# A DLRM interaction kernel: which rounds are added by a transfer, and which queue issues the spreading copies

## The chip, the cores and the metric

One Trainium2 chip, one of its cores. The metric is the device time of one execution in microseconds. The kernel before took 1281.73 us (median of 3 runs, 1281.61 to 1281.95).

## The reference

A batch of 2048 rows has 40 embedding fields of 64 numbers each, looked up by index. Every pair of fields (780 of them) gives one number through its own 64 x 64 matrix, and the 780 numbers with 16 dense ones go through a three-layer perceptron.

```python
e = jnp.stack([tbl_f[ids[:, f]] for f in range(40)], axis=1)      # 2048 x 40 x 64
p = inputs[:, rowidx]                                             # first field of a pair
q = inputs[:, colidx]                                             # second field
z = jnp.einsum('bie,fie,bif->bi', p, param, q)                    # 780 numbers a row
h = jnp.concatenate([z, dense_ctx], axis=1)
h = jnp.maximum(h @ W_top1 + b_top1, 0.0)                         # 796 -> 512
h = jnp.maximum(h @ W_top2 + b_top2, 0.0)                         # 512 -> 256
y = h @ W_top3                                                    # 256 -> 1
```

## The kernel before, in words

The batch is worked off in four quarters of 512 rows. A quarter is 200 jobs, numbered 0 to 199 below. A job contracts one weight matrix (128 x 128, two halves of 64 rows at once on TensorE) with embeddings, which gives u in PSUM (L517 and L519, or L512 and L514 for the one "inner" job of a group), and VectorE multiplies u with other embeddings into prod (L473, L478, L482, L484). Fields come in ten groups G of four. Group G has G rounds of four jobs and then a "cross" and an "inner" job; its first job is START[G] = 2 G G: 0, 2, 8, 18, 32, 50, 72, 98, 128, 162.

The products of a round still have to be added over their partitions. TensorE does this with a matrix of ones (`sum_batch`, L543, into z_ps), 13 jobs after the round's last (`Z_LAG`). A round has four jobs whose products can be added in pairs first. `added_by` decides who does that: for "dma" a transfer issued by GpSimd adds one half of the round's products onto the other (L374, 1 MB, `accum_op=ALU.add`), and TensorE's sum then has 4 matmuls; for "pool" GpSimd adds them itself (L378); for None nobody does, and TensorE takes 8 matmuls. Before the change every third round (i % 3 == 2, i counting the rounds of a quarter) is left to TensorE, but for the second half of quarter 4, where GpSimd adds these. A round added by a transfer is called a folded round.

Embeddings come by gathers of GpSimd (L358, 640 of them), one pair of fields in eight, which TensorE transposes into x_ps (L496). ScalarE copies x_ps to q_sb (L394); x_ps is a single bank, so what TensorE writes there next (another pair, or a layer of the perceptron of the quarter before, L554, L560, L566) waits for that copy. From q_sb four small transfers a pair spread the halves to emb_t, where VectorE reads them (`spread_pair`, L324). Before the change SP issues these, in one queue with the loads of the weight chunks (L310), five jobs' weights each, into three slots. SP works strictly in order: where a spread waits for its copy, the next chunk waits behind it.

The order of work on every engine is written out by job number: `pair_position` says at which job a pair is transposed and copied (in quarters 2 to 4 at -14, -10, -9, -5, 0, 3, 7, 11, 23 and 24 for the first ten, then 12 and 8 jobs ahead of each group), `gather_position` when it is gathered, `h1_position` and its like when a layer runs (first layer from jobs 13, 19, 25 and 31). Every engine walks through the jobs in this order and never passes a wait. ScalarE also copies each finished block of z_ps to z_t (L416); TensorE's first sum of the next block waits for it.

Of the kernel before, what the change touches and what calls it, by code (L numbers as in the profile page):

```python
# [10 lines left out]
ACT = mybir.ActivationFunctionType  # L11
# [3 lines left out]
E = 64  # L15
BATCH = 2048
QUARTERS = 4
QB = BATCH // QUARTERS
# [4 lines left out]
QUADS = FIELDS // 4  # L23
Q = E // 2
# [6 lines left out]
START = []  # L31
# [4 lines left out]
JOBS = len(JOB_LIST)  # L36
# [1 line left out]
END = QUARTERS * JOBS  # L38
CHUNK = 5
CHUNKS = JOBS // CHUNK  # L40
W_SLOTS = 3
NAT_SLOTS = 7
Q_SLOTS = 6
U_SLOTS = 3
# [2 lines left out]
DMA = 16  # L47
# [69 lines left out]
def added_by(t, n):  # L117


    r = ROUND_END.get(n)  # L120
    if r is None:
        return None
    i = [m for m in range(len(ROUNDS)) if ROUNDS[m][1] == 4].index(r)
    if t == 0 and n < START[6] or t == QUARTERS - 1 and n >= JOBS - 10:
        return None
    if i % 3 == 2:
        return "pool" if t == QUARTERS - 1 and n > START[7] else None
    return "dma"


# [60 lines left out]
def build(nc, tables, ids, w_chunks, w1, b1, w2, b2, w3, dense_t, identity, ones_two, ones_four, out):  # L191
    with ExitStack() as ctx:
        def sb(name, shape, dt=F32):
            return ctx.enter_context(nc.sbuf_tensor(name, shape, dt))
# [10 lines left out]
        q_sb = sb("q_sb", [P, Q_SLOTS, QB])  # L205

        emb_t = sb("emb_t", [P, QUADS - 1, 2, QB])
# [2 lines left out]
        z_t = sb("z_t", [P, KT, QB])  # L210
        h1 = sb("h1", [P, H1 // P, QB])
        h2 = sb("h2", [P, H2 // P, QB])
        y_row = sb("y_row", [1, QB])
        w1_sb = sb("w1_sb", [P, KT, H1])
        w2_sb = sb("w2_sb", [P, H1 // P, H2])
        w3_sb = sb("w3_sb", [P, H2 // P])
        b1_sb = sb("b1_sb", [P, H1 // P])
        b2_sb = sb("b2_sb", [P, H2 // P])
        ident = sb("ident", [P, P])
        two = sb("two", [P, 62])  # L220
        four = sb("four", [P, 60])

# [2 lines left out]
        x_ps = ps("x_ps", [P, QB])  # L225
# [9 lines left out]
        spread = [sem(f"spread_{s}") for s in range(Q_SLOTS)]  # L235
        x_ready = sem("x_ready")
        x_taken = sem("x_taken")
        u_ready = sem("u_ready")
        prod_ready = sem("prod_ready")
# [6 lines left out]
        y_copied = sem("y_copied")  # L246
# [50 lines left out]
        def q_slot(t, p):  # L297
            return (t * PAIRS + p) % Q_SLOTS
# [5 lines left out]
        @block.sync  # L304
        def _(sp):
            def load_w(g):
                if g >= W_SLOTS:

                    sp.wait_ge(u_ready, (g - W_SLOTS + 1) * CHUNK)
                sp.dma_start(w_sb[:, g % W_SLOTS, :, :].rearrange("p n m -> p (n m)"), w_chunks[g % CHUNKS]  # L310
                             ).then_inc(w_loaded[g % W_SLOTS], DMA)

            def spread_pair(t, p):
                G, h = divmod(p, 2)
                if G == QUADS - 1:
                    return
                sp.wait_ge(x_taken, x_number["pair", t, p] + 1)
                if t > 0:

                    sp.wait_ge(prod_ready, (t - 1) * JOBS + START[QUADS - 1] + 4 * G + 4)  # L320
                for f in range(2):
                    for half in range(2):
                        rows = 32 * (2 * h + f)
                        sp.dma_start(emb_t[rows:rows + Q, G, half, :],  # L324
                                     q_sb[E * f + Q * half:E * f + Q * half + Q, q_slot(t, p), :]
                                     ).then_inc(spread[q_slot(t, p)], DMA)

            sp.dma_start(ids_sb[:, 0, :], ids[:, 0, :]).then_inc(ids_loaded, DMA)
            sp.dma_start(ident[:], identity).then_inc(consts_loaded, DMA)
            sp.dma_start(two[:], ones_two).then_inc(consts_loaded, DMA)  # L330
            sp.dma_start(four[:], ones_four).then_inc(consts_loaded, DMA)
            for g in range(W_SLOTS):
                load_w(g)
            sp.dma_start(ids_sb[:, 1:, :], ids[:, 1:, :]).then_inc(ids_rest_loaded, DMA)
            for j in range(END):
                for t, p in pairs_at[j]:
                    spread_pair(t, p)
                if j == START[3]:
                    sp.dma_start(w1_sb[:], w1).then_inc(mlp_weights_loaded, DMA)
                    sp.dma_start(w2_sb[:], w2).then_inc(mlp_weights_loaded, DMA)  # L340
                    sp.dma_start(w3_sb[:], w3).then_inc(mlp_weights_loaded, DMA)
                    sp.dma_start(b1_sb[:], b1).then_inc(mlp_weights_loaded, DMA)
                    sp.dma_start(b2_sb[:], b2).then_inc(mlp_weights_loaded, DMA)
                g, at = divmod(j, CHUNK)
                if at == CHUNK - 1 and g + W_SLOTS < QUARTERS * CHUNKS:
                    load_w(g + W_SLOTS)
# [35 lines left out]
        @block.scalar  # L382
        def _(act):
            def load_dense(t):
                act.dma_start(z_t[DENSE_ROW:P, LAST, :], dense_t[:, t * QB:t * QB + QB]).then_inc(dense_loaded, DMA)

            def copy_pair(t, p):
                act.wait_ge(x_ready, x_number["pair", t, p] + 1)
                if t * PAIRS + p >= Q_SLOTS:

                    at, before = divmod(t * PAIRS + p - Q_SLOTS, PAIRS)
                    act.wait_ge(prod_ready, at * JOBS + START[before // 2 + 1])
                    act.wait_ge(spread[q_slot(t, p)], spreads(at, before) * 4 * DMA)
                nc.scalar.activation(q_sb[:, q_slot(t, p), :], x_ps[:], ACT.Copy).then_inc(x_taken, 1)  # L394

            def relu_h1(t, m):
                act.wait_ge(x_ready, x_number["h1", t, m] + 1)
                nc.scalar.activation(h1[:, m, :], x_ps[:], ACT.Relu, bias=b1_sb[:, m:m + 1]).then_inc(x_taken, 1)

            def relu_h2(t, m):  # L400
                act.wait_ge(x_ready, x_number["h2", t, m] + 1)
                nc.scalar.activation(h2[:, m, :], x_ps[:], ACT.Relu, bias=b2_sb[:, m:m + 1]).then_inc(x_taken, 1)

            def copy_y(t):
                act.wait_ge(x_ready, x_number["y", t, 0] + 1)
                if t > 0:
                    act.wait_ge(y_stored, t * DMA)
                nc.scalar.activation(y_row[:], x_ps[0:1, :], ACT.Copy).then_inc(x_taken, 1)
                act.wait_ge(x_taken, x_number["y", t, 0] + 1)
                act.dma_start(out[:, t * QB:t * QB + QB], y_row[:]).then_inc(y_stored, DMA)  # L410

            def copy_z(t, b):
                act.wait_ge(summed, t * NB + b + 1)
                z_block = PLACES[BATCHES[b][0]][0]
                rows = slice(0, DENSE_ROW if z_block == LAST else P)
                nc.scalar.activation(z_t[rows, z_block, :], z_ps[rows, :], ACT.Copy).then_inc(z_copied, 1)  # L416

            load_dense(0)
            for j in range(END):
                for t, p in pairs_at[j]:  # L420
                    copy_pair(t, p)
                for t, m in h1_rest_at[j]:
                    if t == 0 and m == 0:
                        act.wait_ge(mlp_weights_loaded, 5 * DMA)
                    relu_h1(t, m)
                    if m == H1 // P - 1:

                        load_dense(t + 1)
                for t, m in h2_at[j]:
                    relu_h2(t, m)  # L430
                for t in y_at[j]:
                    copy_y(t)
                for t, b in sums_at[j]:
                    if closes(b):
                        copy_z(t, b)
            for j in range(END, END + Z_LAG):
                for t, b in sums_at[j]:
                    if closes(b):
                        copy_z(t, b)
            for m in range(H1 // P):  # L440
                act.wait_ge(tail_ready, m + 1)
                nc.scalar.activation(h1[:, m, :], u_banks[:, m, :], ACT.Relu, bias=b1_sb[:, m:m + 1]
                                     ).then_inc(tail_taken, 1)
            for m in range(H2 // P):
                act.wait_ge(tail_ready, H1 // P + m + 1)
                nc.scalar.activation(h2[:, m, :], u_banks[:, 4 + m, :], ACT.Relu, bias=b2_sb[:, m:m + 1]
                                     ).then_inc(tail_taken, 1)
            act.wait_ge(tail_ready, H1 // P + H2 // P + 1)
            act.wait_ge(y_stored, (QUARTERS - 1) * DMA)
            nc.scalar.activation(y_row[:], x_ps[0:1, :], ACT.Copy).then_inc(y_copied, 1)  # L450
            act.wait_ge(y_copied, 1)
            act.dma_start(out[:, (QUARTERS - 1) * QB:], y_row[:]).then_inc(y_stored, DMA)
            act.wait_ge(y_stored, QUARTERS * DMA)

        @block.vector
# [227 lines left out]
```

## Time and profile before

| what | us |
|---|---|
| median of 3 runs | 1281.73 |
| the profiled execution's own time | 1281.14 |
| its span, first to last instruction | 1279.4 |
| TensorE busy | 1213.6 (95%) |
| VectorE busy | 935.3 (73%) |
| GpSimd busy | 756.9 (59%) |
| ScalarE busy | 84.5 (7%) |
| transfers of GpSimd's queue (gathers and adds), share of 16 DMA engines | 54.7% |
| transfers of SP's queue | 18.4% |

The profile is of one execution. Busy time is what an engine spends on instructions; waits and the issuing of transfers don't count, save on GpSimd, where a gather or an add holds the engine for about 1 us while it is set up. TensorE's matmuls of 32-bit numbers appear as two records each, and several small ones run side by side, so groups are read by the time from one to the next. The DMA share is the mean busy share of the core's 16 DMA engines; it can pass 1 where packets of different queues overlap.

In the profile the kernel's quarters begin at about 29, 342, 644 and 945 us.

### The profile page before, as it was taken

The numbers are of one execution on the slowest core, as the hardware profiler recorded it, in microseconds if no ns is written. First come the engines' busy times: TensorE is split into PE (matmuls) and PEld (weight loads), VectorE is DVE, ScalarE is ACT, GpSimd is POOL, SyncE is SP. The second block draws the span as 40 slices with busy tenths as digits, with TensorE's granted clock in tenths as the row PEclk, the third lists the DMA queues.
The fourth block names the chain that finished last, engine by engine and source line by source line (L and its number), as shares of the span: only waits on it lengthen the run. The fifth ranks groups of instructions, "written<-read, shape, count | busy, mean of one in ns | idle before, by whom it ended". The sixth has DMA issues, their size and how long they took to land.

```text
span 1279.4 us, 15067 instructions
## 1 busy us (share of the span) xinstructions
PE 1213.6 (95%) x6016; PEld 427.6 (33%) x6016; DVE 935.3 (73%) x840; ACT 84.5 (7%) x137; POOL 756.9 (59%) x767
## 2 busy tenths in 40 slices
PE   1379999999999999999999999999999999999999
PEld 0123333333333333333333333333333333333333
DVE  0248888989854688898864578988885568899970
ACT  0000000000100000000010000000011000000001
POOL 6777757577643567776763447777764355773310
PEclk9879999999999999999999999999999999999999
DMA  3244359998955789998995569999995477998840
GB/s 85 61 131 110 84 133 202 217 199 190 226 127 125 162 183 204 205 209 189 221 204 108 126 150 208 206 219 196 203 213 126 109 172 174 214 197 201 187 108 0
DMA packets 74684, 210.56 MB, mean 165 GB/s; under 512 B 20020, under 2 KB 20404, under 8 KB 60536
## 3 DMA queue, kind: packets, MB, share of 16 engines
q0 software_dynamic: 36176, 135.31, 54.7%
q1 hardware_dynamic: 38304, 74.15, 18.4%
q8 instruction: 48, 0.79, 0.2%
q10 hardware_dynamic: 136, 0.14, 0.0%
q14 instruction: 20, 0.16, 0.0%
HBM read 76.35 MB, written 0.01 MB: 60 GB/s over the span
## 4 chain that ended last, share of the span: by engine, by line
PE 85%; POOL 6%; DMA 4%; DVE 2%; issue 2%; DVEq 0%; ACT 0%; POOLq 0%
PE u L517 49%; PE z_ps L543 19%; PE x_ps L554 6%; POOL nat L358 6%; PE x_ps L496 3%; PE u L512 3%; DMA w_sb<-in_w_chunks 2%; DVE prod L473 2%; PE u L554 2%; PE x_ps L560 2%; DMA prod<-prod 1%; PE u L519 1%; PE u L611 1%; PE x_ps L566 0%; POOL prod L378 0%
## 5 line engine op out<-in xcount | busy, mean ns | idle before, releaser
L473 DVE TENSOR_TENSOR prod<-u,emb_t 128x1024 f32<-128x1024 f32 x720 | 835.2, 1218 | 227.9 <-PE u L519 225.3
L517 PE MATMUL u<-q_sb,w_sb 64*128 64x512 f32 x1520 | 735.1, 613 | 3.9 <-DMA w_sb<-in_w_chunks 2.9
L519 PE MATMUL u<-q_sb,w_sb 64*128 64x512 f32 x1520 | 735.5, 614 | 0.0
L358 POOL DMA_INDIRECT nat<-in_tbl,ids_sb x640 | 618.3, 966 | 197.1 <-issue 194.2
L517 PEld LDWEIGHTS u<-q_sb,w_sb 64*128 64x128 f32 x1520 | 262.1, 187 | 415.2 <-issue 248.5
L543 PE MATMUL z_ps<-prod,four 128*32 128x512 f32 x1952 | 272.3, 600 | 2.8 <-DVE prod L484 1.5
L519 PEld LDWEIGHTS u<-q_sb,w_sb 64*128 64x128 f32 x1520 | 262.1, 188 | 0.0
L374 POOL DMA_DIRECT2D prod<-prod x109 | 105.8, 971 | 252.4 <-DVE prod L473 233.8
L543 PEld LDWEIGHTS z_ps<-prod,four 128*32 128x32 f32 x1952 | 52.5, 108 | 171.7 <-issue 97.6
L496 PE MATMUL x_ps<-ident,nat 128*128 128x128 f32 x320 | 55.3, 298 | 56.8 <-DMA nat<-in_tbl,ids_sb 56.8
L394 ACT ACTIVATE q_sb<-x_ps 128x512 f32<-128x512 f32 x80 | 47.8, 598 | 648.6 <-PE x_ps L496 623.5
L554 PE MATMUL x_ps<-z_t,w_sb 128*128 128x512 f32 x168 | 78.5, 607 | 0.0
L478 DVE TENSOR_TENSOR prod<-u,q_sb 128x1024 f32<-128x1024 f32 x40 | 48.7, 1217 | 36.5 <-PE u L519 36.5
L496 PEld LDWEIGHTS x_ps<-ident,nat 128*128 128x128 f32 x320 | 35.3, 146 | 117.9 <-issue 70.8
L482 DVE TENSOR_TENSOR prod<-u,q_sb 64x512 f32<-64x512 f32 x40 | 27.2, 681 | 38.2 <-PE u L514 38.2
L554 PEld LDWEIGHTS x_ps<-z_t,w_sb 128*128 128x128 f32 x168 | 29.9, 189 | 47.6 <-issue 47.6
L378 POOL TENSOR_TENSOR prod<-prod 128x1024 f32<-128x1024 f32 x14 | 32.8, 2362 | 21.3 <-DVE prod L473 21.2
L514 PE MATMUL u<-q_sb,w_sb 64*128 64x512 f32 x80 | 44.9, 641 | 0.0
L512 PE MATMUL u<-q_sb,w_sb 64*128 64x512 f32 x80 | 44.9, 641 | 0.0
L543 PE MATMUL z_ps<-prod,two 128*32 128x512 f32 x240 | 42.4, 605 | 0.0
L416 ACT ACTIVATE z_t<-z_ps 128x512 f32<-128x512 f32 (+1 forms) x28 | 16.7, 597 | 311.3 <-PE z_ps L543 311.3
L484 DVE TENSOR_TENSOR prod<-u,q_sb 64x512 f32<-64x512 f32 x40 | 27.8, 695 | 0.6
(24 smaller groups left out, 136.9 us busy)
## 6 DMA issues: line engine op xcount, KB each, us to landing
prod<-prod POOLq DMA_DIRECT2D x109, 1024.0 KB, 8.4
w_sb<-in_w_chunks SPq DMA_DIRECT2D x160, 320.0 KB
emb_t<-q_sb SPq DMA_DIRECT2D x288, 64.0 KB
nat<-in_tbl,ids_sb POOLq DMA_INDIRECT x640
w_sb<-in_w SPq DMA_DIRECT2D x1, 1792.0 KB, 7.9
w_sb<-in_w SPq DMA_DIRECT2D x1, 512.0 KB, 8.4
ids_sb<-in_ids SPq DMA_DIRECT2D x1, 240.0 KB, 4.4
z_t<-in_dense_t ACTq DMA_DIRECT2D x4, 32.0 KB, 2.0
```

Source lines behind the costliest of these rows:

```text
L358: nc.gpsimd.indirect_dma_start(out=nat[:, g % NAT_SLOTS, b, f, :], out_offset=None, in_=tables[2 * p + f], in_offset=bass.IndirectOffsetOn ...
L374: nc.gpsimd.dma_start(prod[:, low:low + 2, :, :], prod[:, high:high + 2, :, :], accum_op=ALU.add).then_inc(folded[FOLD_DMA[j] % FOLD_SEMS] ...
L394: nc.scalar.activation(q_sb[:, q_slot(t, p), :], x_ps[:], ACT.Copy).then_inc(x_taken, 1)
L473: nc.vector.tensor_tensor(prod[:, slot, :, :], u[:, j % U_SLOTS, :, :], emb_t[:, g, half:half + 1, :].to_broadcast([P, 2, QB]), ALU.mult). ...
L478: nc.vector.tensor_tensor(prod[:, slot, :, :], u[:, j % U_SLOTS, :, :], q_sb[:, s:s + 1, :].to_broadcast([P, 2, QB]), ALU.mult).then_inc(p ...
L496: mm = nc.tensor.transpose(x_ps[:, b * P:b * P + P], nat[:, g % NAT_SLOTS, b, :, :].rearrange("p a e -> p (a e)"), ident[:])
L512: nc.tensor.matmul(u[:, j % U_SLOTS, 1, :], w[0:E, :], q_sb[0:E, q_slot(t, p), :], start=True, stop=True)
L514: nc.tensor.matmul(u[:, j % U_SLOTS, 0, :], w[E:P, :], q_sb[E:P, q_slot(t, p - 1), :], start=True, stop=True).then_inc(u_ready, 1)
L517: nc.tensor.matmul(u[:, j % U_SLOTS, 0, :], w[0:E, :], q_sb[0:E, q_slot(t, p), :], start=True, stop=True)
L519: nc.tensor.matmul(u[:, j % U_SLOTS, 1, :], w[E:P, :], q_sb[E:P, q_slot(t, p), :], start=True, stop=True).then_inc(u_ready, 1)
L543: mm = nc.tensor.matmul(z_ps[32 * a:32 * a + 32, :], pattern, prod[:, PROD_SLOT[t * JOBS + n], a % 2, :], start=(half == 0 and opens(r, a) ...
L554: mm = nc.tensor.matmul(to, w1_sb[:, k, m * P:m * P + P], z_t[:, k, :], start=(k == 0), stop=(k == LAST))
```

## The change

`added_by` gives every round of the first half (n < START[7] = 98) of quarters 2 to 4 to a transfer. That changes 21 rounds, 7 a quarter: those that end at jobs 15, 29, 43, 57, 69, 83 and 95. The spreads are issued by ScalarE, each pair's four right behind its copy. SP loads weights only, and these have four slots; the room for the fourth comes from y_row, which now lies in the first row of h2.

```diff
-W_SLOTS = 3
+W_SLOTS = 4
@@ def added_by(t, n):
     if t == 0 and n < START[6] or t == QUARTERS - 1 and n >= JOBS - 10:
         return None
+    if t > 0 and n < START[7]:
+        return "dma"
     if i % 3 == 2:
-        return "pool" if t == QUARTERS - 1 and n > START[7] else None
+        return "pool" if t == QUARTERS - 1 else None
     return "dma"
@@ build
-        y_row = sb("y_row", [1, QB])
+        y_row = h2[0:1, 0, :]
@@ def _(sp):
-            def spread_pair(t, p):
...
-                        sp.dma_start(emb_t[rows:rows + Q, G, half, :],
...
             for j in range(END):
-                for t, p in pairs_at[j]:
-                    spread_pair(t, p)
@@ def _(act):
+            def spread_pair(t, p):
+                G, h = divmod(p, 2)
+                if G == QUADS - 1:
+                    return
+                act.wait_ge(x_taken, x_number["pair", t, p] + 1)
+                if t > 0:
+                    act.wait_ge(prod_ready, (t - 1) * JOBS + START[QUADS - 1] + 4 * G + 4)
+                for f in range(2):
+                    for half in range(2):
+                        rows = 32 * (2 * h + f)
+                        act.dma_start(emb_t[rows:rows + Q, G, half, :],
+                                     q_sb[E * f + Q * half:E * f + Q * half + Q, q_slot(t, p), :]
+                                     ).then_inc(spread[q_slot(t, p)], DMA)
@@ relu_h2
+                if m == 0 and t > 0:
+                    act.wait_ge(y_stored, t * DMA)
@@ copy_y
-                if t > 0:
-                    act.wait_ge(y_stored, t * DMA)
@@ for j in range(END):
                 for t, p in pairs_at[j]:
                     copy_pair(t, p)
+                    spread_pair(t, p)
@@ tail
+            act.wait_ge(y_stored, (QUARTERS - 1) * DMA)
             for m in range(H2 // P):
...
-            act.wait_ge(y_stored, (QUARTERS - 1) * DMA)
```

TensorE in quarter 2, around the third layer of quarter 1 (L566 before, L569 in the changed file) and the sum of the round that ends at job 43 (z_ps, L543 before, L546 after). Before:

```order
L566 MATMUL x_ps<-h,w_sb 1x512 x2
L517 MATMUL u<-q_sb,w_sb 128x512
L519 MATMUL u<-q_sb,w_sb 128x512
L543 MATMUL z_ps<-prod,four 32x512 x8
L517 MATMUL u<-q_sb,w_sb 128x512
L519 MATMUL u<-q_sb,w_sb 128x512
```

The same place in the changed kernel:

```order
L569 MATMUL x_ps<-h,w_sb 1x512 x2
L520 MATMUL u<-q_sb,w_sb 128x512
L522 MATMUL u<-q_sb,w_sb 128x512
L546 MATMUL z_ps<-prod,four 32x512 x4
L520 MATMUL u<-q_sb,w_sb 128x512
L522 MATMUL u<-q_sb,w_sb 128x512
```

The sum has half its matmuls; everything around it stays where it was.

ScalarE in quarter 2, from the first layer's second output (h, L398 before, L399 after) over the copies of pairs 8 and 9 (q_sb, L394 before, L380 after). Before:

```order
L398 ACTIVATE h<-x_ps,b_sb 128x512 x2
L394 ACTIVATE q_sb<-x_ps 128x512 x2
L398 ACTIVATE h<-x_ps,b_sb 128x512 x2
L385 DMA z_t<-in_dense_t 16x512
L394 ACTIVATE q_sb<-x_ps 128x512 x2
L402 ACTIVATE h<-x_ps,b_sb 128x512
```

The same place in the changed kernel:

```order
L399 ACTIVATE h<-x_ps,b_sb 128x512 x2
L380 ACTIVATE q_sb<-x_ps 128x512
L393 DMA emb_t<-q_sb 32x512 x4
L380 ACTIVATE q_sb<-x_ps 128x512
L393 DMA emb_t<-q_sb 32x512 x4
L399 ACTIVATE h<-x_ps,b_sb 128x512 x2
L371 DMA z_t<-in_dense_t 16x512
```

Four issues stand now behind each copy, and so between the copies of pairs 8 and 9. SP's row, in which the four issues of each of 72 pairs stood between the chunk loads, is left with the chunk loads and the few constant loads.

## Rows read from the trace of the kernel before

**Rows 1.** Page, part 1: busy us (share of the span) xinstructions

```profile
PE 1213.6 (95%) x6016; PEld 427.6 (33%) x6016; DVE 935.3 (73%) x840; ACT 84.5 (7%) x137; POOL 756.9 (59%) x767
```

**Rows 2.** Windows: stretch, its length, busy by engine, clock, DMA share, GB/s

```profile
488.00:500.00 12.00, 12.00 (x68) 4.53 (x62) 9.60 (x10) 1.20 (x2) 9.50 (x10) 1.00 1.01 238
1099.00:1111.00 12.00, 12.00 (x67) 4.32 (x66) 9.62 (x9) 0.60 (x1) 9.14 (x10) 1.00 1.06 239
...
451.00:535.00 84.00, 82.86 (x447) 28.86 (x450) 71.92 (x65) 4.77 (x8) 58.31 (x60) 1.00 0.90 200
...
510.00:643.00 133.00, 132.99 (x716) 45.85 (x714) 118.24 (x106) 7.13 (x12) 94.59 (x98) 1.00 0.93 207
```

**Rows 3.** Waits of TensorE: engine line <- released by: us, times, longest us

```profile
PE u L517 <- DMA w_sb<-in_w_chunks: 2.9, 3, 1.1
...
PE z_ps L543 <- DMA prod<-prod: 1.3, 1, 1.3
```

**Rows 4.** Timeline of TensorE: start us, us, what, [idle before]

```profile
389.12 1.12 PE L554 MATMUL x_ps<-z_t,w_sb 128*128 128x512 f32 x2
...
478.86 0.69 PE L517 MATMUL u<-q_sb,w_sb 64*128 64x512 f32 x1 [1.14 <-DMA w_sb<-in_w_chunks]
...
487.12 1.92 PE L543 MATMUL z_ps<-prod,four 128*32 128x512 f32 x16
488.98 0.69 PE L517 MATMUL u<-q_sb,w_sb 64*128 64x512 f32 x1
...
534.76 1.06 PE L543 MATMUL z_ps<-prod,four 128*32 128x512 f32 x8
535.76 0.69 PE L517 MATMUL u<-q_sb,w_sb 64*128 64x512 f32 x1
...
1185.53 1.07 PE L543 MATMUL z_ps<-prod,four 128*32 128x512 f32 x8
...
1190.16 1.07 PE L543 MATMUL z_ps<-prod,four 128*32 128x512 f32 x8
```

**Rows 5.** Timeline of VectorE, quarter 4

```profile
1193.76 11.41 DVE L473 TENSOR_TENSOR prod<-u,emb_t 128x1024 f32<-128x1024 f32 x10
```

**Rows 6.** Timeline of SP's queue, quarter 2

```profile
385.30 7.38 SPq L324 DMA_DIRECT2D emb_t<-q_sb  x8
...
458.17 10.68 SPq L324 DMA_DIRECT2D emb_t<-q_sb  x8
468.90 8.19 SPq L310 DMA_DIRECT2D w_sb<-in_w_chunks  x3
```

**Rows 7.** DMA queues, 1227 to 1236 us: packets, MB, share of 16 engines

```profile
q0 software_dynamic: 145, 1.05, 57.7%
```

**Rows 8.** Line 374, all 109 adds

```profile
DMA to landing us min/median/max: 7.7/8.4/10.0
```

**Rows 9.** Chain that ended last, 1136 to 1156 us: start, us, what

```profile
1137.05 1.01 POOL prod L374
...
1139.37 13.67 DMA prod<-prod
```

**Rows 10.** Line 374, 1136 to 1138.5 us: the add issued at 1137.05

```profile
DMA to landing us min/median/max: 9.3/9.3/9.3
```

**Rows 11.** Timeline of GpSimd, quarter 2

```profile
449.43 0.96 POOL L374 DMA_DIRECT2D prod<-prod  x1 [3.38 <-DVE prod L473]
...
519.31 0.94 POOL L358 DMA_INDIRECT nat<-in_tbl,ids_sb  x1 [0.31 <-issue]
520.25 1.00 POOL L374 DMA_DIRECT2D prod<-prod  x1
```

**Rows 12.** Line 324, all spreads: duration ns min/median/max, first and last start

```profile
L324 SPq DMA_DIRECT2D emb_t<-q_sb x288: 507/592/3106, 16.7 to 1145.1; - x144
```

**Rows 13.** Timeline of ScalarE, the copies of pairs 8 and 9

```profile
384.67 0.60 ACT L394 ACTIVATE q_sb<-x_ps 128x512 f32<-128x512 f32 x1 [0.96 <-PE x_ps L496]
386.32 0.60 ACT L394 ACTIVATE q_sb<-x_ps 128x512 f32<-128x512 f32 x1 [1.05 <-PE x_ps L496]
```

More of the change, by code:

```diff
@@ L311, in load_w @@
                              ).then_inc(w_loaded[g % W_SLOTS], DMA)
-            def spread_pair(t, p):
[L314 to L317, printed above, removed]
-                if t > 0:
[L320 to L323, printed above, removed]
-                        sp.dma_start(emb_t[rows:rows + Q, G, half, :],
-                                     q_sb[E * f + Q * half:E * f + Q * half + Q, q_slot(t, p), :]
-                                     ).then_inc(spread[q_slot(t, p)], DMA)
             sp.dma_start(ids_sb[:, 0, :], ids[:, 0, :]).then_inc(ids_loaded, DMA)
@@ L405, in copy_y @@
                 act.wait_ge(x_ready, x_number["y", t, 0] + 1)
-                if t > 0:
-                    act.wait_ge(y_stored, t * DMA)
-                nc.scalar.activation(y_row[:], x_ps[0:1, :], ACT.Copy).then_inc(x_taken, 1)
+                nc.scalar.activation(y_row, x_ps[0:1, :], ACT.Copy).then_inc(x_taken, 1)
                 act.wait_ge(x_taken, x_number["y", t, 0] + 1)
-                act.dma_start(out[:, t * QB:t * QB + QB], y_row[:]).then_inc(y_stored, DMA)
+                act.dma_start(out[:, t * QB:t * QB + QB], y_row).then_inc(y_stored, DMA)
             def copy_z(t, b):
@@ L448, in _ @@
             act.wait_ge(tail_ready, H1 // P + H2 // P + 1)
-            act.wait_ge(y_stored, (QUARTERS - 1) * DMA)
-            nc.scalar.activation(y_row[:], x_ps[0:1, :], ACT.Copy).then_inc(y_copied, 1)
+            nc.scalar.activation(y_row, x_ps[0:1, :], ACT.Copy).then_inc(y_copied, 1)
             act.wait_ge(y_copied, 1)
-            act.dma_start(out[:, (QUARTERS - 1) * QB:], y_row[:]).then_inc(y_stored, DMA)
+            act.dma_start(out[:, (QUARTERS - 1) * QB:], y_row).then_inc(y_stored, DMA)
             act.wait_ge(y_stored, QUARTERS * DMA)
```

## The prediction

> **What bounds the kernel now.** I read the page's busy times first: TensorE 95%, VectorE 73% [rows 1]. Then the windows by stage: from 444 us on TensorE is busy through nearly every stretch, while the DMA share goes from 0.90 over the 84 us that this text turns on to 0.93 in the second half of quarter 2 [rows 2]. So TensorE sets the pace, and behind it stand 16 DMA engines that are nearly full. Third, TensorE's own waits: apart from the gathers at the very start, which the change doesn't touch, it loses 2.9 us to late weight chunks and 1.3 us to one transfer-add [rows 3].
>
> **Part 1, the sums.** A round added by a transfer needs 4 matmuls of z_ps where another needs 8 (the trace shows each as two records). The timeline gives the price: from the first z_ps record to the next contraction 488.98 - 487.12 = 1.86 us for 8, and 535.76 - 534.76 = 1.00 us for 4 [rows 4]. Seven rounds of a quarter change sides, those whose last jobs are 15, 29, 43, 57, 69, 83 and 95, so 21 in all: -21 x 0.86 = -18.1 us of TensorE's time. VectorE doesn't take this over: where two folded rounds follow each other late in quarter 4, their sums stand 1190.16 - 1185.53 = 4.63 us apart, and TensorE has no gap there [rows 4]; VectorE, when it never waits, makes ten products in 11.41 us [rows 5], so four in 4.6.
>
> **Part 2, the weight loads.** SP issues the spreads of pairs 12 and 13 as one row of 10.68 us, and only behind it, at 468.90, the chunk that TensorE gets 1.14 us late at 478.86 [rows 4, 6]. It happens once in each of quarters 2 to 4: 2.9 us [rows 3]. With SP free and a fourth slot the load goes out five jobs earlier: -2.9 us.
>
> **Part 3, the DMA engines.** What is bought with DMA time must be there. One transfer-add alone, the last of the kernel, takes 57.7% of 9 us, 5.2 us of all 16 engines [rows 7], and one with nothing before it lands 7.7 us after its issue [rows 8], so 2.5 us of that are fixed. Two that queue behind each other: the first is issued at 1137.05 and lands 9.3 us later, at 1146.3, the second lands 13.67 us after 1139.37, at 1153.0; the second thus took 6.7 us, with weight loads and spreads between its packets [rows 9, 10].
> The place where this is tight is the run of rounds that end at jobs 53, 57, 61, 65, 69, 75, 79, 83, 87, 91, 95, 101 and 105. Before, 9 of these 13 are transfers, now all. In quarter 2 the first is issued at 449.43 and TensorE wants the last at 534.76 [rows 4, 11]: 85.3 us. Less 4 saved sums (3.4) and the chunk's 1.1 this becomes 80.8 us. Needed are 2.5 + 13 x 6.7 = 89.6 us. TensorE is then 8.8 us short in each quarter.
> A second way, by bytes: 200 GB/s over 84 us are 16.8 MB, four more transfers of 1.05 MB make 21.0, and the most that any 12 us here moved is 239 GB/s [rows 2]: 87.9 us, 7.1 short. I take 8 us a quarter, +24 us.
> Bounds: at 5.2 us a transfer, with the other traffic for nothing, 70 us suffice and no stall is left (0). The other end counts shares: 0.90 x 84 = 75.6 us are busy, of which 9.65 transfers (the 9 and some two thirds of the next one, issued before 535) at 5.2 are 50.2, leaving 25.4 for the rest; (25.4 + 67.6)/13 = 7.15 us each, 95.5 us in all, 14.7 short, +44 us. The value I take is nearest to the row of the queued pair.
> What this does to the gain: of the seven sums only those at 15, 29 and 43 stand where the DMA engines have room; the four others and the chunk's wait are saved on an engine that then waits for the transfers anyway. The wait ends up on z_ps, in sum_batch.
>
> **Part 4, ScalarE.** 288 spreads at a median issue time of 592 ns, up to 3106 [rows 12], move behind the copies. Mostly nothing waits: a pair's copy ends before its spreads, and the pairs are 4 or more jobs apart. The tight place is pairs 8 and 9 at jobs 23 and 24, followed by the first layer at 25. The copy of pair 8 ends at 385.27, its four issues take half of 7.38 us, to 389.0, the copy of pair 9 ends at 389.6, and TensorE's first layer, which needs x_ps free, starts at 389.12 [rows 4, 6, 13]: 0.5 to 0.6 us late, three times, about +2 us with the hand-over. Bounds: 0 if issues are short, and at the 1.33 us of the crowded row at 458.17 [rows 6] 2.2 us each, +7.
> Putting y_row into h2 costs nothing: the new wait of relu_h2 is for a store a quarter old, and in the tail for one long landed.
>
> **Sum.** -18.1 - 2.9 + 24 + 2 = +5.0 us on the profiled execution's 1281.14 us; the median of the runs is 0.6 higher. 1281.73 + 5.0 = 1287 us. It breaks even at 6.3 us of stall a quarter.
>
> **Rivals.**
> A, faster: the DMA engines take it. For it: single windows show shares of 1.01 and 1.06 [rows 2], so packets of different queues overlap, and each add has slack before TensorE waits: the one issued at 520.25 lands by the median of 8.4 us at 528.7, its sum stands at 534.76 [rows 4, 8, 11]. Against: 1.06 is the highest, and the queued pair shows 6.7, not 5.2. With a stall of 0 to 2 us a quarter: 1281.7 - 21 + 2 + 3 = 1266 us.
> A rule speaks for A as well. The Trainium skill, page "DMA: Bandwidth & Descriptors", section "Anatomy of one DMA — SWDGE (gpsimd) path", fits a GpSimd transfer as 2.0 us plus its bytes over 436 GB/s. By it a megabyte would occupy the engines for 2.4 us, an estimate from that page, the 13 for 31 us, nothing would queue, and the time would be that of A. By that rule the trace disagrees: an add with nothing beside it holds them for 5.2 us [rows 7].
> B, slower still: ScalarE's sequencer. In the full stretches four issues take 5.3 us [rows 6], and a z copy, which TensorE's next block waits for, or the next pair's copy stands behind them. The stall decides from where eight issues exceed the four jobs (about 5 us) between one block's last sum and the next one's first; priced at 3 us at each of the three quarter boundaries, on top of the forecast: 1287 + 9 = 1296 us. For it: the issue time is longest where the share is highest. Against: SP's row of eight holds its waits for the copies too, so an issue is shorter than that.
> C: GpSimd is late, not the engines. It works 58.3 of the 84 us and has gaps of 0.30 us ahead of gathers [rows 2, 11], some 73 to 76 us in all; four more issues make it about 77 to 80 of 80.8. It fits just, but adds up to 3 us to each add's lateness. That looks the same on TensorE and is inside the numbers of A (upper end) and of the forecast.
>
> **Chances.** Forecast (stall of 4 to 13 us a quarter, 1277 to 1300, most of it slower) 0.60; A 0.28; B 0.10; the rest (the chunk's wait stays, or nothing moves) 0.02. What a measurement can tell from no change is 0.2%, 2.6 us. Faster is A and a small part of the forecast: 0.30; same 0.10; slower 0.60. The range takes in most of A and stops short of the +44: 1266 to 1302.
>
> **What would show it.** In the changed profile: 168 fewer z_ps records of TensorE; the weight wait of 2.9 us gone; a wait of TensorE's z_ps for prod<-prod, from 1.3 us to 20 or more, its pieces between job 65 and 118 of quarters 2 to 4; the share there at 1.0; the median landing of an add well above 8.4 us [rows 8]. Landings that stay under 10 us and a z_ps wait under 5 us make A true. A stall on x_ps or z_ps released by ScalarE of more than 7 us makes B true. The forecast is wrong if the first halves become shorter by more than 4 us each.

## The result, and the profile after

The changed kernel takes 1297.5 us, the median of 4 runs (1296.43 to 1298.51), beside 1281.84 us for the kernel before (1281.61 to 1281.99). The ratio is 1.0121, 95% interval 1.0109 to 1.0133: slower by 15.7 us, where +5.0 was forecast. The profiled execution took 1297.71 us, its span is 1295.8 against 1279.4 us.

The page's busy times and DMA queues of the changed kernel, which answer to [rows 1]:

```profile
span 1295.8 us, 14770 instructions
PE 1200.6 (93%) x5848; PEld 423.4 (33%) x5848; DVE 935.1 (72%) x840; ACT 84.3 (7%) x137; POOL 781.9 (60%) x788
...
q0 software_dynamic: 39200, 157.34, 61.4%
```

TensorE has 168 records fewer (21 x 8) and 13.0 us less work, and still ends 16.4 us later. Its waits, which answer to [rows 3]:

```profile
PE x_ps L499 <- DMA nat<-in_tbl,ids_sb: 59.9, 8, 14.8
PE z_ps L546 <- DMA prod<-prod: 22.2, 15, 3.3
PE z_ps L546 <- DVE prod L476: 3.2, 2, 1.7
PE x_ps L557 <- ACT q_sb L380: 3.0, 3, 1.0
PE z_ps L546 <- DVE prod L481: 2.2, 1, 2.2
```

The row of late weight chunks is gone. In its place stand 15 waits for transfer-adds, and two further rows of z_ps, 5.4 us, are put down to VectorE: these are waits for several things at once of which VectorE's product was the last event in the records, in the same run of rounds (a third such row, 1.5 us late in quarter 4, is in the kernel before too). The landings of the adds (min, median, max; [rows 8] had 7.7/8.4/10.0) and two pieces of the chain of waits in quarter 2 (start, us, what):

```profile
DMA to landing us min/median/max: 7.8/9.4/18.5
...
475.39 13.38 DMA prod<-prod
...
503.87 18.53 DMA prod<-prod
```

The adds run later and later behind each other. The window from the issue of the first add of the crowded run (the round that ends at job 53) to the sum of the last (job 105), called the stretch below, has the DMA engines full, where [rows 2] had a share of 0.90 and 200 GB/s. Windows of the changed kernel: stretch, its length, busy by engine, clock, DMA share, GB/s:

```profile
452.45:541.85 89.40, 81.85 (x409) 28.12 (x408) 73.22 (x66) 4.77 (x8) 64.07 (x65) 0.98 1.02 233
...
80.00:90.00 10.00, 1.89 (x6) 1.22 (x8) 1.20 (x1) 0.60 (x1) 7.55 (x9) 0.65 0.83 297
...
832.00:834.00 2.00, 2.00 (x8) 0.81 (x6) 0.72 (x1) 0.00 (x0) 0.00 (x0) 0.52 1.04 270
834.00:836.00 2.00, 2.00 (x12) 0.67 (x8) 1.96 (x3) 0.00 (x0) 0.97 (x1) 1.00 0.99 231
```

**Where the 16.4 us of the span are.** The two traces, lined up by TensorE's instructions:

| place | us | read from |
|---|---|---|
| start of quarter 1 | +3.6 | gathers behind the perceptron's weights |
| sums at jobs 15 and 29, six in all | -5.2 | 6 x 0.86 |
| the stretch, rounds 53 to 105 | +15.4 | 89.4, 91.9, 89.6 us against 85.3, 85.2, 85.0 |
| first layer, three times | +3.2 | ScalarE's issues ahead of a copy |
| the rest | -0.6 | the remainder |

The second was in the forecast, the stretch and the first layer with another size; the first was not in it. At the start, SP no longer waits for the spreads of a pair before it issues the 2.3 MB of the perceptron's weights. SP's queue in the changed kernel, and TensorE's wait behind it:

```profile
80.34 0.43 SPq L325 DMA_DIRECT2D w_sb<-in_w  x1
...
88.11 1.12 PE L499 MATMUL x_ps<-ident,nat 128*128 128x128 f32 x4 [8.18 <-DMA nat<-in_tbl,ids_sb]
```

and the same two, with the window, in the kernel before:

```profile
88.93 0.58 SPq L339 DMA_DIRECT2D w_sb<-in_w  x1
...
84.70 1.12 PE L496 MATMUL x_ps<-ident,nat 128*128 128x128 f32 x4 [4.81 <-DMA nat<-in_tbl,ids_sb]
...
80.00:90.00 10.00, 5.30 (x16) 2.63 (x18) 2.89 (x4) 0.60 (x1) 7.56 (x9) 0.66 0.35 87
```

The weights leave 8.6 us earlier, and the gathers that TensorE is waiting for at that moment share the engines with them: a share of 0.83 at 297 GB/s instead of 0.35 at 87. Nobody needs these weights before the first layer, which in the kernel before starts at 359.94 us, in quarter 2.

### The profile page after: what moved, and what is told of

Same layout as the page of the kernel before. It is cut to its first block, busy times and chain, and to the rows that moved or that the text cites. A ratio compares the mean times of both kernels' runs of the same rounds, so it can differ in the third digit from the quotient of the medians.

```text
span 1295.8 us, 14770 instructions
## 1 busy us (share of the span) xinstructions
PE 1200.6 (93%) x5848; PEld 423.4 (33%) x5848; DVE 935.1 (72%) x840; ACT 84.3 (7%) x137; POOL 781.9 (60%) x788
## 3 DMA queue, kind: packets, MB, share of 16 engines
q0 software_dynamic: 39200, 157.34, 61.4%
## 4 chain that ended last, share of the span: by engine, by line
PE 75%; DMA 9%; POOL 8%; DVE 3%; issue 3%; ACTq 1%; ACT 0%; DVEq 0%; POOLq 0%
PE u L520 43%; PE z_ps L546 16%; DMA prod<-prod 9%; POOL nat L344 7%; PE x_ps L557 6%; PE x_ps L499 3%; DVE prod L476 3%; PE u L515 2%; PE u L557 2%; PE x_ps L563 2%; ACTq L393 1%; PE u L522 1%; POOL prod L360 1%; PE u L614 1%; DMA nat<-in_tbl,ids_sb 0%
## 5 line engine op out<-in xcount | busy, mean ns | idle before, releaser
L546 PE MATMUL z_ps<-prod,four 128*32 128x512 f32 x1784 | 255.4, 603 | 29.1 <-DMA prod<-prod 22.2
L360 POOL DMA_DIRECT2D prod<-prod x130 | 127.0, 977 | 243.3 <-DVE prod L476 239.4
L546 PEld LDWEIGHTS z_ps<-prod,four 128*32 128x32 f32 x1784 | 47.7, 108 | 186.2 <-issue 89.1
L380 ACT ACTIVATE q_sb<-x_ps 128x512 f32<-128x512 f32 x80 | 47.8, 597 | 667.8 <-PE x_ps L499 549.8
L546 PE MATMUL z_ps<-prod,two 128*32 128x512 f32 x240 | 42.4, 605 | 0.0
```

What stands on the lines that cost most here:

```text
L360: nc.gpsimd.dma_start(prod[:, low:low + 2, :, :], prod[:, high:high + 2, :, :], accum_op=ALU.add).then_inc(folded[FOLD_DMA[j] % FOLD_SEMS] ...
L546: mm = nc.tensor.matmul(z_ps[32 * a:32 * a + 32, :], pattern, prod[:, PROD_SLOT[t * JOBS + n], a % 2, :], start=(half == 0 and opens(r, a) ...
```

## The experiments

All were timed beside the kernel before (medians of 1281.8 to 1282.7 us). The order of the argument: the first three take the change apart, the half-size adds and half-size weights test what the stall is, the next five look for how many adds the engines bear, and the last two ask what the queue change is needed for.

**The adds alone.** The kernel before, with only the adding rule changed:

```diff
+    if t > 0 and n < START[7]:
+        return "dma"
     if i % 3 == 2:
-        return "pool" if t == QUARTERS - 1 and n > START[7] else None
+        return "pool" if t == QUARTERS - 1 else None
```

> The kernel before with the 21 more transfer-adds alone; spreads stay with SP, three slots. Theory (the DMA engines are full between job 53 and 118): the stall on z_ps is there without the moved spreads. 1281.8 - 5.2 (the six sums at jobs 15 and 29) + 15 (the crowded stretch as the changed kernel shows it) = 1291 to 1292; the wait for the weight chunk is swallowed by the stall or adds up to 3. Rival (the loss comes from the moved queues): 1281.8 - 18 = 1264.

Measured 1300.2 us, ratio 1.0137 (1.012 to 1.0154), 8 us above the theory. TensorE's waits, the longest one of quarter 2, and the window:

```profile
PE u L519 <- DMA w_sb<-in_w_chunks: 24.5, 10, 4.9
PE z_ps L545 <- DMA prod<-prod: 2.6, 2, 1.9
...
479.66 1.04 PE L519 MATMUL u<-q_sb,w_sb 64*128 64x512 f32 x1 [4.58 <-DMA w_sb<-in_w_chunks]
...
452.00:535.00 83.00, 74.56 (x368) 25.92 (x367) 66.79 (x60) 3.58 (x6) 56.57 (x59) 0.96 1.02 227
```

The rival, that the loss comes with the moved queues, is out. But the theory does not hold as it was told either: the sums hardly wait; with three slots it is the weight chunks that come late. Two causes meet here. One wait in each quarter, 4.5 to 4.9 us and 14.1 of the 24.5 us together, stands where four rounds are enough to make it, behind SP's row of spreads (the run with the old queues below, which also shows why such a wait costs more than itself). The other seven, 10.4 us, stand later, with the DMA share at 1.02; that the full engines make them is likely, but this run alone does not separate the two.

**The queues alone.** The changed kernel with the old adding rule.

> The changed kernel with the old rule for who adds a round; spreads with ScalarE, SP with weights only, four slots. Theory: -2.9 (chunk wait gone) + 3.5 (first layer behind the copy of pair 9, three times 1.1 to 1.2) + 3.5 (perceptron weights now loaded at 80 us, into the gathers of pair 7) = 1286. Rival (the queues cost nothing): 1279.

Measured 1292.15 us, ratio 1.008 (1.0063 to 1.0097), 6 above the expectation. So more than half of the slowdown comes with a part that moves no work onto a full resource. In the profiled execution, whose span is 9.3 us longer than before, the chunk waits are gone as priced (-3.1 us); the start costs +3.3; and around the first layer 1.1, 4.0 and 3.9 us are lost in quarters 2 to 4 by the lined-up traces. ScalarE's timeline in quarter 3 (ACTq is its issues), TensorE's first layer behind it, and a window of it show why:

```profile
689.88 5.33 ACTq L391 DMA_DIRECT2D emb_t<-q_sb  x4
695.34 0.60 ACT L378 ACTIVATE q_sb<-x_ps 128x512 f32<-128x512 f32 x1 [5.49 <-issue]
...
695.99 5.40 PE L555 MATMUL x_ps<-z_t,w_sb 128*128 128x512 f32 x8 [2.22 <-ACT q_sb L378]
...
697.00:699.00 2.00, 2.00 (x4) 0.80 (x3) 0.00 (x0) 0.00 (x0) 0.00 (x0) 0.50 0.59 131
```

Four spreads take 5.33 us to issue here, 1.33 each, and the copy that frees x_ps stands behind them. TensorE waits 2.22 us for it, and then the layer takes 5.40 us where it took 3.70 in the kernel before, because the granted clock behind the wait is 0.50: that is how a wait of 2.2 us comes to cost 4.0.

**The perceptron's weights later.** The changed kernel, loads at the fifth block's start:

```diff
-                if j == START[3]:
+                if j == START[4]:
```

> The changed kernel with the five loads of the perceptron's weights at job 32 instead of 18. Theory: the first wait of TensorE for gathers beyond 80 us falls from 8.2 back to 4.8 us, so 1297.5 - 3.5 = 1294. Rival (the late gather comes from ScalarE's spreads or from the fourth slot): no change.

Measured 1293.9 us, ratio 1.0089 (1.0072 to 1.0106). The 3.6 us come back, and the wait for gathers is 56.3 us, below the 56.8 of before. This term is settled.

**Half-size adds.** The changed kernel; each transfer moves half of its bytes, with the same instructions and the same count:

```diff
-                    nc.gpsimd.dma_start(prod[:, low:low + 2, :, :], prod[:, high:high + 2, :, :], accum_op=ALU.add
+                    nc.gpsimd.dma_start(prod[:, low, :, :], prod[:, high, :, :], accum_op=ALU.add
```

> The changed kernel whose transfer-adds move only the first half of each round's products (half the bytes, same number of issues; half of the sums is left without its second addend). Theory (the engines' time): the stall of 31 us on z_ps is gone, 1297.5 - 31 = 1266 to 1267. Rival (GpSimd's queue is late): the number of issues is the same, so 1290 or more. Rival (ScalarE's issues): no less than 1290 either.

Half of every such round is then left without its second addend. Measured 1262.37 us, ratio 0.9846 (0.983 to 0.9863), 4 us below the expectation, mostly because the first layer's waits went too. Landing of the adds, its window over the same stretch, the queue that carries adds and gathers, and ScalarE's issues of pair 8 in quarter 2:

```profile
DMA to landing us min/median/max: 4.5/5.3/7.3
...
452.00:535.00 83.00, 83.00 (x429) 29.14 (x430) 75.51 (x68) 5.36 (x9) 65.07 (x66) 1.00 0.81 175
...
q0 software_dynamic: 39200, 89.18, 38.6%
...
388.19 2.45 ACTq L393 DMA_DIRECT2D emb_t<-q_sb  x4
```

TensorE never stops in 83 us, no z_ps wait for an add and no first-layer wait is left, and the gain is 19.4 us: the 18.1 of the sums, the 2.9 of the chunks and the 1.3 of the one wait for an add [rows 3], less 2.9 at the start by the lined-up traces. GpSimd issues as many adds as before, and ScalarE as many spreads, so neither the number of issues nor that of packets (39200 in both kernels) is the cause; the bytes on the engines are. This also prices a transfer in traffic, as an estimate that takes the gathers of the same queue to be unchanged: its engine time falls from 0.614 x 1295.8 = 796 us to 0.386 x 1259.8 = 486 us, 2.4 us for half a transfer, 4.8 for a whole one.

**Half-size weight chunks.** The run below with all adds and both mends, in which the chunk loads after the first four bring 64 of 128 partitions, so that half of the weights are old ones.

```diff
+                rows = slice(0, P if g < W_SLOTS else P // 2)
+                sp.dma_start(w_sb[rows, g % W_SLOTS, :, :].rearrange("p n m -> p (n m)"), w_chunks[g % CHUNKS][rows, :]
```

> All 21 adds with the mended queues, but every weight chunk after the first four is loaded for its first 64 partitions only (the other half keeps old numbers, so the result is not the reference's). Theory (one budget of engine time for all traffic): 12.4 chunk loads of some 1.1 us in each crowded stretch become half, 6.8 us a quarter, 20 of the 31 us of stall: 1292.4 - 20 = 1272, with 1269 to 1279 allowed. Rival (the adds have a limit of their own, whatever else runs): 1290 or more.

Measured 1279.15 us, ratio 0.9976 (0.9967 to 0.9986): 13.2 us better than with whole chunks, where 20 were expected; it lies 0.15 us outside the range that was allowed. The adds themselves are untouched, and they still come earlier (9.3 us in the median and 17.7 at most, against 9.8 and 20.3): adds and chunk loads draw on one budget of engine time, and the rival is out. Window and the queue of the chunk loads in the run with whole chunks, then the same two and the wait with half:

```profile
452.00:535.00 83.00, 74.70 (x370) 26.14 (x368) 67.33 (x60) 3.58 (x6) 57.46 (x59) 0.96 1.02 231
...
q1 hardware_dynamic: 24480, 55.26, 12.7%
...
452.00:535.00 83.00, 77.23 (x399) 26.85 (x396) 71.92 (x64) 4.18 (x7) 61.05 (x62) 1.00 1.02 220
...
q1 hardware_dynamic: 14496, 29.70, 7.5%
...
PE z_ps L551 <- DMA prod<-prod: 14.5, 10, 2.6
```

The two queue rows say why 20 was too much: 0.127 x 1291.2 = 164 us of engine time became 0.075 x 1276.6 = 96, so the 156 halved loads saved some 0.44 us each, and not the half of 1.1 us that the expectation took. 12.4 of them in each of the three stretches are 16 us, where 13.2 were measured.

**All adds, both mends.** The changed kernel with the later perceptron weights, and for the tight pair the issues moved behind the next pair's copy:

```diff
                     copy_pair(t, p)
+                    if t > 0 and p == 8:
+                        continue
+                    if t > 0 and p == 9:
+                        spread_pair(t, 8)
                     spread_pair(t, p)
```

> The changed kernel (all 21 more adds) with the perceptron's weights loaded at job 32 and the spreads of pair 8 issued behind the copy of pair 9. Theory: the stall for adds stays whole (31 us) and the two side costs go: 1297.5 - 3.5 (start) - 3.5 (first layer's wait for ScalarE, three times 1.1) = 1290.5. If the moved spreads were what fills the engines, it would come down further, under 1285.

Measured 1292.37 us, ratio 1.0069 (1.0052 to 1.0085), 1.9 us above the expectation. The first layer's wait is gone, the z_ps waits stay (17.7 us in 12 pieces for adds, and 9.7 put down to VectorE and issue). What is left is the adds; by the lined-up traces their three stretches lose 3.3 us more than in the changed kernel, so taking the first layer's 3.2 us away gave back only 1.5 against the run with the later weights.

**How many adds.** The same kernel with the added rule limited: to the first three rounds of the seven, `n < START[5]`; to four, `n < START[5] + 8`; to five, `n < START[6]`. The other rounds are added as in the kernel before.

> The same, but only the rounds that end at jobs 15, 29 and 43 of quarters 2 to 4 are added by a transfer in addition, none in the crowded stretch. Theory: nine sums at 0.86 us saved in full, 7.7 us, the chunk's 2.9 us too, nothing lost: 1281.8 - 10.6 = 1271. If transfers cost TensorE time wherever they stand, 1276 or more.

> The same with the round of job 57 as well. Between job 53 and 69 four adds follow each other: 2.5 + 4 x 6.7 = 29.3 us from the issue of the first, the sum of the fourth stands later than that, so no stall: 1271.2 - 2.6 = 1268.7. If the stall starts with the first further add, 1271 or more.

> The same with the rounds of jobs 57 and 69. Seven adds in a row (53 to 79): 2.5 + 7 x 6.7 = 49.4 us, against some 48 us from the issue of the first to the sum of the last: about 1 us short in each quarter, which eats the 0.86 saved. 1268 to 1270. If the engines still have room, 1266.

A fourth of this family takes the first four and, instead of the round at job 69, the one at job 95 behind the tightest place:

```diff
-    if t > 0 and n < START[7]:
+    if t > 0 and (n < START[5] + 8 or n == START[6] + 23):
```

> The kernel with four more rounds a quarter (jobs 15, 29, 43, 57) and the mended queues, and the round of job 95 as well. Then five adds follow each other from 87 to 105: 2.5 + 5 x 6.7 = 36 us from the issue of the first, and before the change 495.9 to 534.8 = 38.9 us less one sum are there, 38.0. By that no stall, 1268.2 - 2.6 = 1265.6. If an add in a crowded place takes longer than 7.1 us, as in the run with five rounds, the gain is eaten: 1268 to 1272.

| rounds added by transfer | adds in all | measured us | ratio (interval) | landing median/max |
|---|---|---|---|---|
| 15, 29, 43 | 118 | 1269.42 | 0.9894 (0.9878 to 0.9911) | 8.9/12.7 |
| and 57 | 121 | 1268.23 | 0.9886 (0.987 to 0.9903) | 8.6/12.9 |
| and 69 | 124 | 1274.29 | 0.9936 (0.992 to 0.9953) | 8.9/15.4 |
| 15, 29, 43, 57, 95 | 124 | 1266.12 | 0.9872 (0.9852 to 0.9893) | 9.0/13.6 |
| all seven | 130 | 1292.37 | 1.0069 (1.0052 to 1.0085) | 9.8/20.3 |

Three of the four expectations held within 2 us; that for five rounds missed by 4 to 6. The reason stands in its waits, and beside it is the run with round 95 instead:

```profile
PE z_ps L550 <- DMA prod<-prod: 8.7, 7, 1.6
```

```profile
PE z_ps L550 <- DMA prod<-prod: 1.8, 1, 1.8
```

With the round at 69, seven adds follow each other (53 to 79) and waits appear at jobs 82 and 92, at the end of that row: 2.5 to 2.8 us a quarter where about 1 was reckoned (the seventh wait, 0.9 us late in quarter 4, is in the run with four rounds too). With the round at 95 instead there are as many adds in the stretch, but the longest rows are four (53 to 65) and five (87 to 105), and the kernel is 8.2 us faster. So what a transfer costs is decided by its neighbours, and one that joins a short row is nearly free: some 2 us gained of the 2.6 that three sums are worth. The version with 15, 29, 43, 57 and 95 is the fastest of those that do the whole work, 16 us under the kernel before.

**Four rounds with the old queues.** The kernel before with `if t > 0 and n < START[5] + 8: return "dma"` and nothing else: SP issues the spreads, three weight slots.

> The kernel before with the rounds of jobs 15, 29, 43 and 57 added by a transfer and nothing else changed: spreads with SP, three slots. Theory: 12 sums at 0.86 us saved (10.3) and the chunk's wait stays (2.9 as before, a little more with one more add ahead of it): 1281.8 - 10.3 = 1271.5 to 1274. Rival (the moved queues are what makes the adds pay): 1278 or more.

Measured 1287.78 us, ratio 1.0044 (1.0033 to 1.0056): the rival holds, the same four rounds that gain 14 us with the new queues lose 6 with the old. TensorE's wait in the whole run; SP's queue in quarter 2; TensorE behind it; and windows of the place:

```profile
PE u L519 <- DMA w_sb<-in_w_chunks: 13.8, 3, 4.9
...
455.56 11.96 SPq L326 DMA_DIRECT2D emb_t<-q_sb  x8
467.57 6.05 SPq L312 DMA_DIRECT2D w_sb<-in_w_chunks  x3
...
479.12 1.22 PE L519 MATMUL u<-q_sb,w_sb 64*128 64x512 f32 x1 [4.87 <-DMA w_sb<-in_w_chunks]
...
480.98 1.06 PE L519 MATMUL u<-q_sb,w_sb 64*128 64x512 f32 x1
481.83 1.06 PE L519 MATMUL u<-q_sb,w_sb 64*128 64x512 f32 x1
...
482.00:484.00 2.00, 2.00 (x8) 0.85 (x6) 1.45 (x2) 0.00 (x0) 0.98 (x1) 0.50 0.00 0
...
486.00:488.00 2.00, 2.00 (x14) 0.69 (x8) 1.17 (x2) 0.00 (x0) 1.39 (x3) 1.00 1.01 197
```

and in the kernel before, around its wait of 1.14 us:

```profile
478.00:482.00 4.00, 3.14 (x16) 1.46 (x16) 3.03 (x3) 0.39 (x1) 0.66 (x2) 1.00 0.49 162
```

The chunk is the one that was 1.14 us late before [rows 4, 6]; there it landed at 478.86, here at 479.12, 0.3 us later; but TensorE now wants it at 474.25 (479.12 - 4.87) instead of 477.72, 3.5 us earlier, which is the four saved sums (4 x 0.86). The whole gain of the adds in front of it turns into waiting. And this wait costs more than itself: behind it the granted clock is 0.50, the lower of the two levels (1.2 GHz), contractions stand 0.85 us apart instead of 0.43, and the eight contractions from 479.12 to the next sum at 485.74 take 6.6 us where they would take some 3.6: another 3 us. After the wait of 1.14 us in the kernel before, the clock had stayed at 1.00.

**The fourth slot alone.** That kernel with W_SLOTS = 4 and y_row in h2, the spreads still on SP.

> The run with the old queues and the four early rounds of quarters 2 to 4 (1287.8 us), with one thing more: the fourth weight slot (and y_row in h2, which makes room for it). SP still issues the spreads. It asks which half of the queue change makes the adds pay: the slot or the move to ScalarE. Theory (the slot): the chunk that came 4.9 us late at 479.12 stood behind SP's row of eight spreads; with four slots that row holds up a load that is wanted five jobs, some 21 us, later, so the waits of 13.8 us for chunks and the half clock behind them go. Expected 1268 to 1271 us, as the run with both halves (1268.2), and TensorE's wait for chunks 0. Rival (the queue): the spreads' row on SP still delays loads past their jobs; then chunk waits of several us stay and the time is 1276 us or more.

Measured 1267.63 us, ratio 0.9887 (0.987 to 0.9903). The theory holds: SP's row of spreads is as long as ever, and nobody waits behind it. Its queue in quarter 2, and TensorE's wait for adds; a wait for chunks has no row:

```profile
456.45 11.19 SPq L326 DMA_DIRECT2D emb_t<-q_sb  x8
...
PE z_ps L546 <- DMA prod<-prod: 0.8, 1, 0.8
```

With these four rounds the move of the spreads to ScalarE thus brings nothing that the slot does not bring (1268.23 us with both and the two mends), and by itself it costs the start and the first layer. All seven rounds with the slot alone were not run.

## Why the prediction was right or wrong, point by point

- **What bounds the kernel, direction, place.** Right. The engines go to 1.02 in the crowded stretch, the wait ends up on z_ps in the sums, the median landing rises from 8.4 to 9.4 us; and the time, 1297.5, lies in the range, but 10.7 us above the value named: the slowdown is three times the +5.0 of the sum. Of the 11.4 us that the span moved beyond it, 7.2 are the stall, 3.6 the start and 1.2 the first layer; the rest is -0.6. The step that failed is the size of the stall in part 3.
- **The sums, -18.1 us.** Right: 168 records fewer, and the run with half-size adds pays all of it out. (TensorE's busy time falls by 13.0 us only; some of its instructions ran at the lower clock.)
- **The weight chunk, -2.9 us.** Right in size: its row is gone. In the changed kernel the gain is swallowed by the stretch; the run with the queues alone shows it (-3.1). But its cause was told with two halves, "SP free and a fourth slot"; the last run shows that the slot alone does it.
- **The stall, +24 us: mis-sized, it measured 31.2.** TensorE loses 9.5, 12.0 and 9.7 us: what the stretch grew by, with its five saved sums and the chunk's wait added. The working that starts from the queued pair, 2.5 + 13 x 6.7 = 89.6 us, came out nearly exact: the stretch took 89.4, 91.9 and 89.6. One queued pair of quarter 4 was all that it stood on, so some of that is luck. Three things were wrong around it. First, the 8.8 us short that follows from it was cut to 8 by the way through bytes: 2.4 us. Second, "less 4 saved sums": the sum of the round that ends at job 43 stands thirteen jobs on, at 56, inside the stretch, so five sums are saved there on an engine that waits anyway, and only two a quarter outside: 2.6 us. The prediction placed that round by its number, not by where its sum stands. Third, quarter 3 lost 2.3 us more than quarter 4. Nearly all of that is one wait, for the add of the round that ends at job 91: 3.29 us, against 1.32 and 1.23 in the other two quarters. TensorE at this sum and the next, in quarter 3 and in quarter 2:

```profile
829.87 1.35 PE L546 MATMUL z_ps<-prod,four 128*32 128x512 f32 x8 [3.29 <-DMA prod<-prod]
...
832.17 1.06 PE L520 MATMUL u<-q_sb,w_sb 64*128 64x512 f32 x1
833.02 1.04 PE L520 MATMUL u<-q_sb,w_sb 64*128 64x512 f32 x1
...
836.14 1.07 PE L546 MATMUL z_ps<-prod,four 128*32 128x512 f32 x8
...
522.53 1.07 PE L546 MATMUL z_ps<-prod,four 128*32 128x512 f32 x8 [1.32 <-DMA prod<-prod]
...
528.80 1.06 PE L546 MATMUL z_ps<-prod,four 128*32 128x512 f32 x8 [1.57 <-DVE prod L476]
```

  Behind the long wait contractions stand 0.85 us apart at a granted clock of 0.52 (windows above), but this is not what quarter 3 lost: the next sum comes 6.27 us later there, and 6.27 us later in quarter 2 too, where TensorE kept its speed and waited 1.57 us instead. Where the next add is late anyway, the slower clock only takes up time that would have been waited. Why the add of round 91 came so late in quarter 3 stays open. The 6.7 us a transfer is a sound price only for a full queue; the run with five rounds shows that it is reached earlier than the sum over the whole stretch says, as each short row of transfers has its own balance.
- **ScalarE, +2 us: mis-sized, +3.2.** The mechanism is the one told, pair 8's issues between the two copies, but they take 4.15 us and not half of 7.38 (the record names VectorE as the releaser of the second copy, which starts 0.12 us behind the last issue):

```profile
388.31 0.60 ACT L380 ACTIVATE q_sb<-x_ps 128x512 f32<-128x512 f32 x1 [0.96 <-PE x_ps L499]
388.94 4.15 ACTq L393 DMA_DIRECT2D emb_t<-q_sb  x4
393.21 0.60 ACT L380 ACTIVATE q_sb<-x_ps 128x512 f32<-128x512 f32 x1 [4.31 <-DVE prod L476]
```

  The bound of the crowded row, 1.33 us an issue [rows 6], is what quarter 3 of the run with the queues alone reached. It cost 4.0 us there and not the 2.2 of the bound, as the clock fell behind the wait; the prediction had no term for that.
- **The start, +3.6 us: missed.** The prediction followed what the removed spreads delayed (a chunk) and not what else on SP's queue stood behind them. It dismissed the start as untouched. The run with later weights proves the cause.
- **y_row, nothing.** Right: no wait row names it.
- **The queues, once more.** What the prediction did not ask is which loss an add makes with the old queues. The adds alone (+18 us) and the four rounds with the old queues (+6) lose to late chunks what the slot gives back; with all seven rounds part of the loss is the full engines'.
- **Rival A, the engines take it.** Wrong for whole transfers; only with half-size ones is there no stall, 1262.4 us. By the fit of the Trainium skill, page "DMA: Bandwidth & Descriptors", section "Anatomy of one DMA — SWDGE (gpsimd) path", a megabyte would hold the engines for 2.4 us, an estimate from that page. The traces disagree for this transfer inside one core's memory: an estimated 4.8 us in traffic from the half-size adds, 5.2 alone [rows 7].
- **Rival B, ScalarE's sequencer.** Its time, 1296, is near what was measured, but not its mechanism: only the first layer loses time, 3.2 us, and no block's z copy is waited for. With ScalarE's wait removed all adds still take 1292.4.
- **Rival C, GpSimd late.** Out: it issues just as many adds in the half-size run, and nothing waits.
- **The chances.** By the prediction's own sum a stall of 4 to 13 us a quarter is 1275 to 1302 us, not 1277 to 1300.

What stays open is why halving a chunk load saves 0.44 us of engine time and not the half of 1.1, and why of 16 us so reckoned 13 arrived; the share stays at 1.02 with fewer bytes moving (220 GB/s), so packets of another size or the queues' turns may matter, which no run here separates.

## What to carry to other kernels

Before work moves from an engine to transfers, count the transfer's engine time, in traffic, over each short row of them between two places where the consumer waits, not over the whole stage; where the row is full, leave one out, and put it into a shorter row instead. When a queue is relieved, list everything that stood behind the removed instructions: what comes earlier may collide with something more urgent. Here a late weight load was mended by one more slot more cheaply than by another queue. A change made of several parts is best run in parts: here the slot with four of the rounds was worth 14 us, and the whole cost 16.

## What the runs showed of the hardware that was not expected

- A wait of TensorE can cost more than itself: 3 us on top of 4.87 with the old queues, 1.7 on top of 2.22 in the run with the queues alone. After waits of 2.22, 3.29 (changed kernel) and 4.87 us the granted clock was 0.50, 0.52 and 0.50, and with the last two contractions stood 0.85 us apart instead of 0.43 for some jobs; after one of 1.14 us it was 1.00. In the changed kernel's stretch the same fall cost nothing, as the next add was late anyway.
- Issuing a spread takes ScalarE a median of 0.62 us but up to 2.63. For pair 8 in quarter 2, four took 4.15 us beside a whole transfer-add and 2.45 beside a half-size one; in quarter 3 of the run with the queues alone they took 5.33, where an add issued at 687.59 landed 9.9 us later. SP had shown the like [rows 6, 12].
- Chunk loads and adds draw on one budget: with half of each chunk the longest landing of an add fell from 20.3 to 17.7 us and the time by 13.2 us.
